# A three-layer attention kernel on eight cores: its 22 tiles in streams of 4, 4, 4, 4, 4 and 2 instead of 3, 4, 4, 4, 4 and 3

## The chip, the cores and the metric

The program runs on all 8 cores of one Trainium2 chip. Each core has its own TensorE (PE in the tables; PEld is its weight load), VectorE (DVE), ScalarE (ACT), GpSimd (POOL) and SyncE (SP, which only issues transfers here). The cores share nothing: each computes 64 of the 512 samples. The metric is the time on the device in microseconds, from the start to the end on the slowest core; lower is better.

## What is computed

A stack of three self-attention layers over 40 fields of 64 numbers per sample, with 2 heads of 64, a residual projection, ReLU and a layer norm, and at the end one number per sample:

```
def _mha(x, Wq, Wk, Wv, Wr, lnw, lnb, H, no):
    q, k, v = (heads(Wq), heads(Wk), heads(Wv))
    att = softmax(einsum('bhfd,bhgd->bhfg', q, k) / sqrt(no))
    o = einsum('bhfg,bhgd->bhfd', att, v)
    o = relu(o + einsum('bfi,oi->bfo', x, Wr))
    mu = mean(o); var = mean((o - mu) ** 2)
    return (o - mu) * rsqrt(var + LN_EPS) * lnw + lnb
...
for l in range(3): h = _mha(h, ...)
return sigmoid(h.reshape(B, -1) @ Wf.T + bf)
```

## The kernel before, in words

A tile is 3 samples, that is 120 rows of 40 fields each, and a core has 22 tiles. The tiles are grouped into six streams of 3, 4, 4, 4, 4 and 3 tiles (`STREAM_TILES`). A unit is one stream in one layer. There are 18 units, numbered 0 to 17: units 0 to 5 are layer 0, 6 to 11 layer 1, 12 to 17 layer 2. Each instruction of a unit covers all of its tiles or half of them, so its free size follows the number of tiles: a projection of keys has 480 columns for 4 tiles and 360 for 3.

Every engine runs a hand-written list of slots (`over_slots`, slots -1 to 19), and a slot works on several units at once. In slot k:

- PE: scores of unit k (`scores`, L985), keys of k+1 (`project_keys`, L919 and L922 for unit 0, L932 for the others), the attention product of k-2 (`attend`, L1014), the transpose of the normalised output that is the input of k+2 (L903), the transpose of the probabilities of k-1 (L998), values and residual of k-1 (`project_values`, L964).
- ACT: `v_hi` of k-2 (L525), the spread copies `q_hi` and `q_lo` of k+1 (L483), `y_hi` of k+1 (L507, one for each head), the variance and mean of k-3 (L555, L560), the exponential of k (L521), ReLU of k-2 (`relu`, L548, in two halves), `x_hi` of k+2 (L471), `pt_hi` of k-1 (L533, two halves).
- DVE: `v_lo` of k-2 (L715), the maximum of k (L690), the moments of k-3 (L749), the shift of k (L696), `y_lo` of k+1 (L682, one for each head), the sum of the exponentials of k (L703), batch-norm statistics of k-2 (L731), the inverse sums of k (L710), `x_lo` of k+2 (L664), `pt_lo` of k-1 (L725). In the last layer the dot products with the read-out weights come on top (L739, two tiles of each unit, all tiles of unit 17).
- POOL: the probabilities of k-1 (L399), then reciprocal deviation (L410) and normalised output (L416) of k-3.

The `_hi` and `_lo` pairs are the two fp16 parts of an fp32 value: ACT rounds, DVE subtracts. In layer 0 the pairs of `y` are made on DVE for both heads of units 0 and 1, and for one head of units 2 to 5, where PE subtracts and ACT copies the other (L941, L512). The input copy `x` (L659) is made by DVE for units 0 to 2 and by POOL (L363) for units 3 to 5.

Two PSUM facts matter. `project_values` of unit k writes the banks that `relu` of unit k-1 reads, two tiles in each bank, so the first tile of each bank waits for that ReLU (`relu_done`). `relu` is issued in two halves, tiles 0 and 1, and then the rest.

The input arrives in five transfers: stream 0 by itself from ACT's queue (L455), streams 1, 2 and 3 apart and streams 4 and 5 together from SP's queue (L312). Their borders follow `STREAM_START`.

Of the kernel before, what the change touches and what calls it, by code (L numbers as in the profile page):

```python
# [13 lines left out]
ROWS = -(-SAMPLES // SPT)  # L14

TILES = 4
STREAM_TILES = [3, 4, 4, 4, 4, 3]
STREAMS = len(STREAM_TILES)
STREAM_START = [sum(STREAM_TILES[:s]) for s in range(STREAMS)]
assert sum(STREAM_TILES) == ROWS and max(STREAM_TILES) == TILES  # L20
# [21 lines left out]
def build(nc, x, w0_qk, w0_vr, w12, ln, read_out, out):  # L42
# [7 lines left out]
    with ctx:  # L50
# [159 lines left out]
        def exists(k):  # L210
            return 0 <= k < UNITS

        def last_layer(k):
            return layer(k) == LAYERS - 1
# [40 lines left out]
        def to_centre(k):  # L255

            return [n for n in (k - 4,) if k < UNITS and exists(n) and last_layer(n)]

        def x_lo_wait(engine, k):
            if layer(k) == 0:  # L260
# [191 lines left out]
        def _(act):  # L452
# [83 lines left out]

            def relu(k, half):
                nt = tiles(k)
                of = slice(0, 2) if half == 0 else slice(2, nt)
                act.wait_ge(o_ready, 2 * k + half + 1)  # L540
                if exists(k - 2) and half == 0:

                    if last_layer(k - 2):
                        act.wait_ge(weighed_done, stream(k - 2) + 1)
                        act.wait_ge(dve_dots_done, stream(k - 2) + 1)
                    else:
                        act.wait_ge(normed_done, k - 1)
                act.activation(o_sb[:, k % 2, of, :], vr_view(1, k)[:, of, :], ACT.Relu).then_inc(relu_done, 1)  # L548
# [89 lines left out]
        def _(dve):  # L638
# [88 lines left out]
            def statistics(k):  # L727
                nt = tiles(k)
                for t in range(nt):
                    dve.wait_ge(relu_done, 2 * k + t // 2 + 1)  # L730
                    ins = dve.bn_stats(stats[:, k % 2, t, :], o_sb[:, k % 2, t, :])  # L731
                ins.then_inc(stats_done, 1)

# [126 lines left out]
        def _(pe):  # L860
# [83 lines left out]
            def project_values(k):  # L944
# [6 lines left out]
                for t in range(tiles(k)):  # L951
                    if k == UNITS - 1 and t == 0:

                        pe.wait_ge(y_lo_copied, H * UNITS)
                    elif exists(k - 1) and t % 2 == 0 and k < UNITS - 1:
                        pe.wait_ge(relu_done, 2 * (k - 1) + t // 2 + 1)
                    if l == 0:
                        xs = x_tile(x0, k, t)
                        parts = ((xs, vr_hi[:, l, :]), (xs, vr_lo[:, l, :]))
# [42 lines left out]
            def attend(k):  # L1002
# [3 lines left out]
                for a in range(2 * nt):  # L1006
# [5 lines left out]
                    at = t * 2 * D + D + h * HD  # L1012
                    for p, v in ((pt_hi, v_hi), (pt_hi, v_lo), (pt_lo, v_hi)):
                        ins = pe.matmul(vr_banks(k)[:, at:at + HD], p[:, k % 2, a, :], v[:, k % 2, t, d], start=False, stop=True, skip_group_check=True)  # L1014
                    if a in (2 * H - 1, 2 * nt - 1):
                        ins.then_inc(o_ready, 1)

            def slot(k):
# [83 lines left out]
```

## Time and profile before

| what | us |
|---|---|
| median of 2 runs | 117.43 (116.9 and 117.95) |
| profiled execution | 117.22 |
| its span on the slowest core (core 7) | 115.5 |
| spans of the eight cores | 112.2 to 115.5 |
| last instruction of DVE ends, start of the output transfer | 110.8 |

| engine | busy us of 115.5 | share |
|---|---|---|
| DVE | 104.7 | 91% |
| PE | 99.5 | 86% |
| ACT | 93.4 | 81% |
| POOL | 85.4 | 74% |
| PEld | 79.8 | 69% |

The page counts an engine as busy while one of its instructions is open. Two neighbouring instructions of DVE or ACT overlap by up to 0.1 us in the trace, so an engine without a gap is seen by starts that follow each other at once. The views used below are the busy time by stretch, the groups of instructions by shape (mean time of one), the lists of waits and the instructions in order of time. In the last the brackets tell how long the engine was idle before an instruction and who released it; short idle times are not printed, and are read from the starts and durations.

### The profile page before, as it was taken

What the parts mean: (1) busy time and instruction counts of PE and PEld (TensorE: products, weight loads), DVE (VectorE), ACT (ScalarE), POOL (GpSimd) and SP (SyncE); (2) the same over time, 40 slices, a digit from 0 to 9 for tenths busy, and PEclk for the clock granted to TensorE, in tenths of its full rate; (3) what the DMA queues carried; (4) which work ended last, traced back from release to release, by engine and by line L of the source; (5) the groups of instructions that cost most, each with busy time, mean ns of one, the idle gap of its engine ahead of it and who ended that gap; (6) DMA issues with size and microseconds to landing.
All of it is one profiled execution on the core that took longest, in us unless ns stands there. A gap on an engine that the chain in (4) does not pass through costs nothing. (4 is left out here: it accounts for less than half of the span.)

```text
span 115.5 us, 3983 instructions; the slowest of 8 cores (112.2 to 115.5 us)
## 1 busy us (share of the span) xinstructions
PE 99.5 (86%) x1412; PEld 79.8 (69%) x1412; DVE 104.7 (91%) x356; ACT 93.4 (81%) x255; POOL 85.4 (74%) x145
## 2 busy tenths in 40 slices
PE   5797999999979999999999999999999978796000
PEld 0245576877959696888889897978888857685000
DVE  5658989999999999999999999999999999899910
ACT  5349998998999989998979889989898867488300
POOL 6640589599999998989596996979997573983900
PEclk9999999999999999999999999999999999999965
DMA  3789100000000000000000000000000000000000
GB/s 82 53 150 344 60 6 0 3 9 0 0 3 6 0 6 0 0 6 0 3 6 3 0 6 0 6 0 0 6 0 6 3 3 6 0 0 0 3 0 0
DMA packets 1435, 2.23 MB, mean 19 GB/s; under 512 B 336, under 2 KB 1032, under 8 KB 1416
## 3 DMA queue, kind: packets, MB, share of 16 engines
q1 hardware_dynamic: 1336, 1.90, 7.6%
q8 instruction: 11, 0.18, 0.7%
q10 hardware_dynamic: 80, 0.09, 0.3%
q14 instruction: 8, 0.07, 0.2%
HBM read 1.99 MB, written 0.00 MB: 17 GB/s over the span
## 5 line engine op out<-in xcount | busy, mean ns | idle before, releaser
L399 POOL TENSOR_TENSOR probs<-expd,rsum_own 120x480 f32<-120x480 f32 (+1 forms) x36 | 32.5, 925 | 1.4
L410 POOL TENSOR_TENSOR rstd<-var_eps,minus_half 120x4 f32<-120x4 f32 (+1 forms) x18 | 17.2, 957 | 7.5 <-ACT var_eps L555 7.4
L985 PE MATMUL s_ps<-y_hi,q_hi 128*128 128x80 f16 x198 | 20.8, 202 | 0.9 <-issue 0.7
L507 ACT ACTIVATE y_hi<-y_ps 128x480 f16<-128x480 f32 (+1 forms) x36 | 18.5, 541 | 3.6 <-PE y_ps L932 2.3
L416 POOL TENSOR_SCALAR normed<-o_sb,neg_mean,rstd 120x128 f32<-120x128 f32 x44 | 19.3, 453 | 2.1 <-POOL rstd L410 2.1
L985 PE MATMUL s_ps<-y_lo,q_hi 128*128 128x80 f16 x198 | 20.8, 202 | 0.0
L725 DVE TENSOR_TENSOR pt_lo<-pt_ps,pt_hi 120x480 f16<-120x480 f32 (+3 forms) x25 | 19.6, 807 | 0.7 <-ACT pt_hi L533 0.5
L985 PEld LDWEIGHTS s_ps<-y_hi,q_hi 128*128 128x128 f16 x198 | 18.1, 100 | 2.6 <-ACT y_hi L507 2.0
L682 DVE TENSOR_TENSOR y_lo<-y_ps,y_hi 128x480 f16<-128x480 f32 (+1 forms) x32 | 18.2, 605 | 1.5 <-ACT y_hi L507 1.5
L985 PEld LDWEIGHTS s_ps<-y_lo,q_hi 128*128 128x128 f16 x198 | 18.1, 100 | 0.3
L533 ACT ACTIVATE pt_hi<-pt_ps 120x480 f16<-120x480 f32 (+1 forms) x36 | 17.6, 554 | 0.0
L998 PE MATMUL pt_ps<-ident,probs 120*120 120x120 f32 x132 | 16.8, 267 | 0.3
L985 PE MATMUL s_ps<-y_hi,q_lo 128*128 128x80 f16 x132 | 15.3, 202 | 0.0
L998 PEld LDWEIGHTS pt_ps<-ident,probs 120*120 120x120 f32 x132 | 14.1, 138 | 0.9 <-POOL probs L399 0.4
L1014 PEld LDWEIGHTS vr_ps<-v_hi,pt_hi 120*128 120x128 f16 x126 | 11.3, 98 | 4.8 <-issue 4.1
L731 DVE BATCH_NORM_STATS2 stats<-o_sb 120x6 f32<-120x128 f32 x66 | 14.3, 276 | 0.0
L1014 PE MATMUL vr_ps<-v_hi,pt_hi 120*128 120x64 f16 x126 | 12.8, 193 | 1.7 <-DVE v_lo L715 1.1
L985 PEld LDWEIGHTS s_ps<-y_hi,q_lo 128*128 128x128 f16 x132 | 13.2, 100 | 0.0
L1014 PE MATMUL vr_ps<-v_hi,pt_lo 120*128 120x64 f16 x126 | 12.8, 193 | 0.0
L1014 PE MATMUL vr_ps<-v_lo,pt_hi 120*128 120x64 f16 x126 | 12.8, 193 | 0.0
L964 PE MATMUL vr_ps<-vr_hi,x_hi 128*128 128x256 f16 x41 | 11.2, 273 | 1.1 <-ACT o_sb L548 0.9
L387 POOL TENSOR_TENSOR rsum_own<-rsum,in_sample 120x24 f32<-120x24 f32 (+1 forms) x18 | 4.1, 227 | 10.5 <-DVE rsum L710 10.3
(128 smaller groups left out, 304.1 us busy)
## 6 DMA issues: line engine op xcount, KB each, us to landing
w_in<-in_w SPq DMA_DIRECT2D x2, 256.0 KB, 6.8
x_t<-in_x SPq DMA_DIRECT2D x1, 420.0 KB, 6.5
x_t<-in_x SPq DMA_DIRECT2D x2, 120.0 KB, 4.9
x_t<-in_x SPq DMA_DIRECT2D x1, 240.0 KB, 5.7
read_out_in<-in_read_out SPq DMA_DIRECT2D x1, 180.5 KB, 6.7
w_qk_in<-in_w_qk SPq DMA_DIRECT2D x1, 128.0 KB, 2.4
w_vr_in<-in_w_vr SPq DMA_DIRECT2D x1, 128.0 KB, 5.3
x_t<-in_x ACTq DMA_DIRECT2D x1, 90.0 KB, 3.4
```

The source lines that it names most:

```text
L399: pool.tensor_tensor(probs[:, half * TILES:half * TILES + nt, :, :], expd[:, k % 2, own, :].rearrange("p a (s f) -> p a s f", s=1).to_broa ...
L410: pool.tensor_tensor(rstd[:, k % NORM_BUFS, 0:nt], var_eps[:, k % 2, 0:nt], minus_half[:, 0:nt], ALU.pow).then_inc(rstd_done, 1)
L416: ins = pool.tensor_scalar(normed[:, stream(k), t, :], o_sb[:, k % 2, t, :], neg_mean[:, k % 2, t:t + 1], rstd[:, k % NORM_BUFS, t:t + 1], ...
L507: act.activation(y_hi[:, h, 0:cols], y_ps[:, h * 512:h * 512 + cols], ACT.Copy).then_inc(y_hi_copied, 1)
L533: act.activation(pt_hi[:, k % 2, half * nt:(half + 1) * nt, 0:P], pt_view(k)[:, half, :, :], ACT.Copy)\
L682: dve.tensor_tensor(y_lo[:, first:end, 0:cols], y_ps[:].rearrange("p (h c) -> p h c", h=H)[:, first:end, 0:cols], y_hi[:, first:end, 0:col ...
L725: dve.tensor_tensor(lo, pt_view(k)[:, first:end, :, :], hi, ALU.subtract).then_inc(pt_lo_copied, end - first)
L731: ins = dve.bn_stats(stats[:, k % 2, t, :], o_sb[:, k % 2, t, :])
L964: ins = pe.matmul(vr_banks(k)[:, t * 2 * D:(t + 1) * 2 * D], xs, w, start=(t % 2 == 0 and m == 0), stop=(m == len(parts) - 1), skip_group_ ...
L985: ins = pe.matmul(s_ps[:, t * H * F:(t + 1) * H * F], xs, y, start=(s == 0 and m == 0), stop=(s == SPT - 1 and m == len(parts) - 1))
L998: ins = pe.transpose(pt_view(k)[:, half, a, :], probs[:, half * TILES + a, :, :].rearrange("p s f -> p (s f)"), ident[0:P, 0:P])
L1014: ins = pe.matmul(vr_banks(k)[:, at:at + HD], p[:, k % 2, a, :], v[:, k % 2, t, d], start=False, stop=True, skip_group_check=True)
```

## The change

The six streams get 4, 4, 4, 4, 4 and 2 tiles. In each layer unit 0 (6, 12) grows from 3 to 4 tiles, and unit 5 (11, 17) shrinks from 3 to 2. Nothing else of the work or of its order is changed; no transfer is added or moved in its queue. The first transfer carries 480 columns instead of 360 (64 partitions, 120 KB instead of 90), the last input transfer 6 tiles instead of 7. The code that halves a unit is made fit for 2 tiles: its ReLU is halved into one and one tile, and both halves wait for the whole attention product.

```
-STREAM_TILES = [3, 4, 4, 4, 4, 3]
+STREAM_TILES = [4, 4, 4, 4, 4, 2]
...
+        def halved_at(k):
+
+            return min(2, tiles(k) - 1)
+
+        def half_of(k, t):
+            return 0 if t < halved_at(k) else 1
...
-                of = slice(0, 2) if half == 0 else slice(2, nt)
-                act.wait_ge(o_ready, 2 * k + half + 1)
+                of = slice(0, halved_at(k)) if half == 0 else slice(halved_at(k), nt)
+
+                act.wait_ge(o_ready, 2 * k + (half if nt > 2 else 1) + 1)
...
-                    dve.wait_ge(relu_done, 2 * k + t // 2 + 1)
+                    dve.wait_ge(relu_done, 2 * k + half_of(k, t) + 1)
...
-                        pe.wait_ge(relu_done, 2 * (k - 1) + t // 2 + 1)
+                        pe.wait_ge(relu_done, 2 * (k - 1) + half_of(k - 1, min(t + 1, tiles(k - 1) - 1)) + 1)
...
-                    if a in (2 * H - 1, 2 * nt - 1):
+                    if a in (halved_at(k) * H - 1, 2 * nt - 1):
```

Three places show what this does to the lists of instructions. The first is DVE at the start of the program (units 0 and 1), before:

```order
L659 TENSOR_TENSOR x<-x_t,x 64x360
L669 SCALAR_TENSOR_TENSOR a_lo<-vr_ps,a_hi 128x256
L682 TENSOR_TENSOR y_lo<-y_ps,y_hi 128x360 x2
L659 TENSOR_TENSOR x<-x_t,x 64x480
L690 TENSOR_REDUCE smax<-s_ps 120x6
L696 TENSOR_TENSOR shifted<-s_ps,smax 120x240
```

The same place on DVE now:

```order
L667 TENSOR_TENSOR x<-x_t,x 64x480
L677 SCALAR_TENSOR_TENSOR a_lo<-vr_ps,a_hi 128x256
L690 TENSOR_TENSOR y_lo<-y_ps,y_hi 128x480 x2
L667 TENSOR_TENSOR x<-x_t,x 64x480
L698 TENSOR_REDUCE smax<-s_ps 120x8
L704 TENSOR_TENSOR shifted<-s_ps,smax 120x320
```

The order is the same; every instruction of unit 0 is a third larger.

The second is ACT in slot 11, where the last unit of layer 1 (unit 11) meets the first of layer 2 (unit 12), before:

```order
L525 ACTIVATE v_hi<-vr_ps 120x512
L483 ACTIVATE q_hi<-x_hi 128x9x40
L483 ACTIVATE q_lo<-x_lo 128x9x40
L507 ACTIVATE y_hi<-y_ps 128x360 x2
L555 ACTIVATE var_eps<-mean_var 120x4
L560 ACTIVATE neg_mean<-mean_var 120x4
L521 ACTIVATE expd<-shifted 120x240
L548 ACTIVATE o_sb<-vr_ps 120x256 x2
L471 ACTIVATE x_hi<-xt_ps 127x480
L533 ACTIVATE pt_hi<-pt_ps 120x4x120 x2
```

ACT in slot 11 now:

```order
L532 ACTIVATE v_hi<-vr_ps 120x512
L490 ACTIVATE q_hi<-x_hi 128x12x40
L490 ACTIVATE q_lo<-x_lo 128x12x40
L514 ACTIVATE y_hi<-y_ps 128x480 x2
L563 ACTIVATE var_eps<-mean_var 120x4
L568 ACTIVATE neg_mean<-mean_var 120x4
L528 ACTIVATE expd<-shifted 120x160
L556 ACTIVATE o_sb<-vr_ps 120x256 x2
L478 ACTIVATE x_hi<-xt_ps 127x480
L540 ACTIVATE pt_hi<-pt_ps 120x4x120 x2
```

The copies for unit 12 grow from 3 to 4 tiles, and the exponential of unit 11 shrinks from 3 to 2.

The third is the end of DVE's list (units 15 to 17), before:

```order
L715 SCALAR_TENSOR_TENSOR v_lo<-y_ps,v_hi 120x384
L725 TENSOR_TENSOR pt_lo<-pt_ps,pt_hi 120x3x120 x2
L749 BN_AGGR mean_var<-stats 120x2 x4
L739 SCALAR_TENSOR_TENSOR dot_terms,dots<-o_sb,wf_scaled 120x128 x2
L731 BN_STATS stats<-o_sb 120x6 x4
L749 BN_AGGR mean_var<-stats 120x2 x4
L731 BN_STATS stats<-o_sb 120x6 x3
L769 SCALAR_TENSOR_TENSOR centred_dots<-mean_var,wf_sum,dots 120x4 x2
L749 BN_AGGR mean_var<-stats 120x2 x3
L777 TENSOR_TENSOR neg_z<-centred_dots,rstd 120x4 x2
L739 SCALAR_TENSOR_TENSOR dot_terms,dots<-o_sb,wf_scaled 120x128 x5
```

The end of DVE's list now:

```order
L723 SCALAR_TENSOR_TENSOR v_lo<-y_ps,v_hi 120x256
L733 TENSOR_TENSOR pt_lo<-pt_ps,pt_hi 120x2x120 x2
L757 BN_AGGR mean_var<-stats 120x2 x4
L747 SCALAR_TENSOR_TENSOR dot_terms,dots<-o_sb,wf_scaled 120x128 x2
L739 BN_STATS stats<-o_sb 120x6 x4
L757 BN_AGGR mean_var<-stats 120x2 x4
L739 BN_STATS stats<-o_sb 120x6 x2
L777 SCALAR_TENSOR_TENSOR centred_dots<-mean_var,wf_sum,dots 120x4 x2
L757 BN_AGGR mean_var<-stats 120x2 x2
L785 TENSOR_TENSOR neg_z<-centred_dots,rstd 120x4 x2
L747 SCALAR_TENSOR_TENSOR dot_terms,dots<-o_sb,wf_scaled 120x128 x4
```

The work on unit 17 is smaller everywhere, and DVE has one dot product less: the first unit of the layer gives one more tile to POOL and ACT instead, since DVE takes two tiles of it as before.

## Rows read from the trace of the kernel before

**Rows 1.** Busy time by stretch, core 7 (columns named in the first line).

```profile
core 7: us, PE busy (x) PEld busy (x) DVE busy (x) ACT busy (x) POOL busy (x), PEclk, DMA share, GB/s
3.00:9.00 6.00, 5.29 (x32) 2.31 (x33) 3.51 (x8) 2.85 (x7) 3.09 (x5) 1.00 0.83 110
53.00:92.00 39.00, 39.00 (x625) 33.97 (x622) 38.94 (x124) 35.61 (x95) 32.01 (x54) 1.00 0.01 3
```

**Rows 2.** DVE at the start: start us, us, instruction, idle before.

```profile
4.78 0.53 DVE L659 TENSOR_TENSOR x<-x_t,x 64x360 f16<-64x360 f32 x1 [0.72 <-ACT x L466]
7.05 0.97 DVE L682 TENSOR_TENSOR y_lo<-y_ps,y_hi 128x360 f16<-128x360 f32 x2 [1.29 <-ACT y_hi L507]
8.97 0.41 DVE L690 TENSOR_REDUCE smax<-s_ps 120x6 f32<-120x240 f32 x1 [0.26 <-PE s_ps L985]
10.06 1.22 DVE L682 TENSOR_TENSOR y_lo<-y_ps,y_hi 128x480 f16<-128x480 f32 x2 [0.24 <-ACT y_hi L507]
```

**Rows 3.** PE at the start, in order of time.

```profile
5.45 0.76 PE L919 MATMUL y_ps<-x,a_hi 128*128 128x360 f16 x2 [0.42 <-DVE x L659]
6.00 0.81 PE L922 MATMUL y_ps<-x,a_lo 128*128 128x360 f16 x2
6.60 1.49 PE L865 MATMUL pt_ps<-zeros 128*128 128x512 f16 x3
8.12 0.20 PE L985 MATMUL s_ps<-y_hi,q_hi 128*128 128x80 f16 x1
```

**Rows 4.** DVE's groups by shape: count, busy us, mean ns, idle before.

```profile
L682 DVE TENSOR_TENSOR y_lo<-y_ps,y_hi 128x480 f16<-128x480 f32 x21 | 12.9, 648 | 0.2 <-ACT y_hi L507 0.2
L682 DVE TENSOR_TENSOR y_lo<-y_ps,y_hi 128x360 f16<-128x360 f32 x11 | 5.3, 522 | 1.3 <-ACT y_hi L507 1.3
L725 DVE TENSOR_TENSOR pt_lo<-pt_ps,pt_hi 120x960 f16<-120x960 f32 x8 | 9.2, 1146 | 0.3 <-ACT pt_hi L533 0.2
L725 DVE TENSOR_TENSOR pt_lo<-pt_ps,pt_hi 120x720 f16<-120x720 f32 x3 | 2.7, 902 | 0.0
L739 DVE SCALAR_TENSOR_TENSOR dot_terms<-o_sb,wf_scaled 120x128 f32<-120x128 f32 x13 | 3.0, 278 | 0.0
```

**Rows 5.** ACT's groups by shape.

```profile
L507 ACT ACTIVATE y_hi<-y_ps 128x480 f16<-128x480 f32 x24 | 13.2, 572 | 2.0 <-PE y_ps L932 1.4
L507 ACT ACTIVATE y_hi<-y_ps 128x360 f16<-128x360 f32 x12 | 5.3, 479 | 1.6 <-PE y_ps L932 0.9 <-PE y_ps L922 0.6
```

**Rows 6.** ACT in slot 11, in order of time.

```profile
64.06 0.60 ACT L525 ACTIVATE v_hi<-vr_ps 120x512 f16<-120x512 f32 x1 [0.33 <-PE vr_ps L964]
65.49 0.93 ACT L507 ACTIVATE y_hi<-y_ps 128x360 f16<-128x360 f32 x2
67.83 1.05 ACT L533 ACTIVATE pt_hi<-pt_ps 120x480 f16<-120x480 f32 x2
```

**Rows 7.** DVE in slot 11, in order of time.

```profile
69.02 1.15 DVE L725 TENSOR_TENSOR pt_lo<-pt_ps,pt_hi 120x960 f16<-120x960 f32 x1
```

**Rows 8.** ACT in slot 5, in order of time.

```profile
34.58 0.21 ACT L555 ACTIVATE var_eps<-mean_var 120x4 f32<-120x4 f32 x1 [0.17 <-DVE mean_var L749]
```

**Rows 9.** PE from slot 7 on: values of unit 6.

```profile
46.22 0.27 PE L964 MATMUL vr_ps<-vr_hi,x_hi 128*128 128x256 f16 x1
46.33 0.27 PE L964 MATMUL vr_ps<-vr_lo,x_hi 128*128 128x256 f16 x1
```

**Rows 10.** DVE's last part, in order of time.

```profile
100.39 0.40 DVE L703 TENSOR_REDUCE ssum<-expd 120x6 f32<-120x240 f32 x1 [0.35 <-ACT expd L521]
105.19 0.37 DVE L749 BATCH_NORM_AGGREGATE mean_var<-stats 120x2 f32<-120x6 f32 x4
109.61 0.28 DVE L777 TENSOR_TENSOR neg_z<-centred_dots,rstd 120x4 f32<-120x4 f32 x2
```

**Rows 11.** POOL's last part, in order of time.

```profile
105.94 1.01 POOL L410 TENSOR_TENSOR rstd<-var_eps,minus_half 120x4 f32<-120x4 f32 x1 [2.31 <-ACT var_eps L555]
107.59 1.86 POOL L410 TENSOR_TENSOR rstd<-var_eps,minus_half 120x4 f32<-120x4 f32 x2
```

## The prediction, made before the changed kernel ran

> **What bounds the kernel now.** I read the busy time by stretch first. From 53 to 92 us DVE is busy 38.94 of 39.00 us, ACT 35.61 and POOL 32.01, and PE shows 39.00 [rows 1]. A busy PE is not PE at its peak, but DVE has no gap worth a name in these six and a half slots: the middle is bound by DVE. The groups by shape say what DVE's work costs for a tile: `y_lo` takes 648 ns for 480 columns and 522 ns for 360, so 126 ns for a tile and head; `pt_lo` 1146 against 902 ns, 244 ns for a tile [rows 4]. The number of instructions and of tiles in a layer stays the same, and these costs rise linearly, so nearly all of DVE's sum is untouched by another division of the 22 tiles. What can change is the time in which DVE stands still. The order of time shows it in two places: at the start, 0.72, 1.29, 0.26 and 0.24 us before the first four groups of unit 0 and 1 [rows 2], and little at the end, 0.35 us before the sums of unit 17 [rows 10]. After its last `neg_z` at 109.61 us only a short chain and the output transfer follow, and the change doesn't touch them.
>
> **Part 1, DVE's own work.** Three differences survive in the sum. In layer 0 DVE makes `y_lo` for both heads of unit 0 (+2 tiles and heads) and for one head of unit 5 (-1): +0.13 us [rows 4]. The input's low half of unit 0 is made by DVE, that of unit 5 by POOL: 0.53 us for 360 columns [rows 2], and with the slope of `y_lo` +0.13. DVE loses one of 13 dot products of 278 ns [rows 4], which overlap, so I count -0.21. Together +0.05 us.
>
> **Part 2, the start.** DVE waits there for a chain that is all unit 0, and each link gets 4 tiles instead of 3:
> - The first transfer brings 120 KB instead of 90. At the 110 GB/s that all queues together moved from 3 to 9 us [rows 1], 30 KB are 0.28 us; if it is hidden by other latency, 0. I take 0.15.
> - ACT's rounding copy of the input: the slope of its `y_hi`, 572 against 479 ns [rows 5], gives +0.09.
> - The first key projections: four matmuls of 360 columns are issued from 5.45 to 6.60 us, 0.29 us each [rows 3]. In proportion, 120 more columns are 0.10 each, and three of them stand before the first head is ready: +0.28 (if only the part that depends on columns grows, at least 0.15).
> - ACT's `y_hi` of the first head: +0.09. The idle time of 1.29 us grows by these two.
> - The scores: 18 matmuls start at 8.12 us and DVE's maximum at 8.97 [rows 2, 3]; less 0.20 for the last one that is 0.036 each, and six more are +0.22. DVE's other work beside it does not grow, so the 0.26 us grow by this.
> - The 0.24 us before `y_lo` of unit 1 [rows 2] shrink by about 0.14, since maximum and shift of unit 0 now last longer.
>
> Sum of DVE's new idle time: 0.15 + 0.09 + 0.28 + 0.09 + 0.22 - 0.14 = 0.69 us. Bounds: 0.4 (transfer hidden, projection at 0.15) to 0.85. The rest by which the first slots get longer is DVE's own work on the larger unit 0, which it has not to do for unit 5 and 17. What hides the larger unit 0 on POOL (probabilities, input copies) is ACT's queue in slots 1 and 2; if that cover fails, some 0.3 us come on top.
>
> The Trainium skill ("DMA: Bandwidth & Descriptors", section "Anatomy of one DMA") puts a transfer at about 2.0 us plus its bytes at 436 GB/s, for the software path; as an estimate 30 KB more would be 0.07 us, and the sum would be 0.08 lower than with my 0.15. No row shows a transfer by itself.
>
> **Part 3, where the layers meet.** In slot 11 DVE works on the small unit 11 while ACT already prepares the large unit 12. ACT goes without a pause from `v_hi` at 64.06 us, which had waited 0.33 us for PE, to the end of `pt_hi` at 67.83 + 1.05 = 68.88 [rows 6]. DVE starts `pt_lo` from it at 69.02 [rows 7], so the margin is 0.14, or 0.10 without the handover. Now:
> - ACT's run gets longer: `q_hi`, `q_lo` and two `y_hi` of one more tile at 0.093 each [rows 5] are +0.37, the exponential with one less about -0.06: +0.31.
> - It starts later, since PE feeds it and is continuous from 46.22 us on. Until then PE has three more value matmuls of unit 6 at 0.11 [rows 9], +0.33, some 0.17 for the larger attention of unit 6, and 0.30 less for the keys of unit 11: +0.20. The values of unit 6 now wait for both halves of the ReLU of unit 5 instead of the first: +0.1. Together +0.3.
> - DVE comes later too. For unit 6 `pt_lo` is +0.24 [rows 4] and `v_lo` about +0.13, for unit 11 maximum, shift and sum about -0.24: +0.13.
>
> ACT's run then ends 0.3 + 0.31 - 0.13 - 0.10 = 0.38 us too late, and DVE waits 0.4. Where layer 0 meets layer 1, in slot 5, PE is not continuous and ACT's run holds an idle time of 0.17 us before `var_eps` [rows 8], which takes up part of the same growth; I take 0.1 there. Bounds for both together: 0 (PE's lead is larger than I think) and 1.0 (0.5 each, the late start counted at both).
>
> Here a rule speaks against my term. PE is 39.00 of 39.00 us busy from 53 to 92 us, its weight loads 33.97, or 87% [rows 1]. The Trainium skill ("Perfetto Trace Analysis", section "Identifying the Most-Contended Engine") says that matmul busy time is a bad measure for TensorE and weight load time a better one. By that PE has 13% in hand, would catch up 0.3 us within a slot, and the sum would be 0.3 to 0.5 lower. The row with 0.33 us of ACT waiting for PE [rows 6] speaks for a PE without slack, so I keep the term.
>
> **Part 4, the end.** It looks like the place where a smaller last stream pays: all that unit 17 does is shorter. But DVE is working nearly all of the time between 105.19 and its last `neg_z` [rows 10]; what is taken from unit 17 has been done earlier for unit 12. Only idle time can be saved, and 0.35 us is all there is in one piece (maybe -0.1). Against it stands POOL: its chain of reciprocal deviations runs from 105.94 to 107.59 + 1.86 = 109.45 us [rows 11], 0.16 before DVE's last product. From the moments at 105.19 DVE will need about 0.5 us less (statistics 0.2, dot 0.2, moments 0.1), POOL only 0.15, so POOL comes level with DVE or ends up to 0.2 later. I take 0 for the end, between -0.2 and +0.3.
>
> **Sum.** 0.05 + 0.69 + 0.5 + 0 = +1.2 us. The profiled execution took 117.22 us (115.5 in its span, 1.7 around it), so 118.4. That is 0.2 below what the median of the two runs, 117.43, would give.
>
> **The rivals.**
> - *The start alone.* The meeting of the layers costs nothing, by the rule above or because PE's lead is larger. 117.22 + 0.05 + 0.69 = 118.0. For it: no idle time on DVE is printed between 25 and 92 us except in one or two places. Against it: the margin of 0.10.
> - *The end decides (faster).* If DVE's stretch at the end is not its own bound but each step waits just long enough for unit 17, then the chain of unit 17 counts: scores 0.3, maximum, shift, exponential and sum 0.3, probabilities 0.4, transposes and `pt_hi` 0.3, statistics and dot 0.4, in all -1.7 us. With half of the start's cost hidden (+0.4) that is 115.9. It decides from the point at which DVE has more than 1 us of idle time after 98 us; the 0.35 us [rows 10] speak against it.
> - *Offsets, no change.* The start costs 0.4, the end gives 0.2, the middle nothing: 117.4.
> - *A gap that is paid twice (slower).* DVE waits for ACT at `pt_lo`, `v_lo` then comes late, PE's attention product and so ReLU and the next values wait, and PE, which has no slack of its own, never catches up. Each meeting would cost some 1.2 us (0.4 seen three times, by DVE, PE and ACT in turn): 2.4 + 0.7 = 3.1, so 120.3. It decides from a gap of about 0.5 us on DVE, the point at which it outlasts PE's lead.
>
> **How the numbers follow.** Forecast (118.1 to 119.2) 0.45; the start alone 0.2; the end decides 0.1; offsets 0.1; paid twice 0.15. Predicted 118.4. The range leaves out the end's case and the far half of the last one: 116.9 to 119.9. About 2% is what a measurement of this kernel tells from no change: faster means under 115.1, slower over 119.8. Faster takes a quarter of the end's case, 0.03; slower most of the last one, 0.12; the rest, 0.85, is within 2%.
>
> **What would show it.** In the changed profile DVE's idle time before unit 0's `y_lo` is near 1.66 us and before its maximum near 0.48. From 25 to 98 us DVE has new gaps only at `y_lo` of unit 12 and `pt_lo` of unit 10, and smaller ones a layer earlier. The last `neg_z` waits for POOL by at most 0.2 us. DVE's busy total is unchanged within 0.2. I am wrong if the start costs less than 0.3 (the larger unit is hidden), if DVE waits over 1 us in total in the middle, or if DVE's idle time after 98 us shrinks by more than it had.

## The result, and the profile after

The changed kernel took 118.8 us (median of 11 runs, 117.35 to 119.33), the kernel before 116.89 us on the same chip (median of 10, 116.51 to 117.95). The ratio is 1.0105, with a 95% interval of 1.0058 to 1.0153; it is taken over fast runs alone, and three of the 11 are slow (119.13 us and more, with cores at a lower clock), which lifts the 118.8. So the change costs some 1.2 us (0.7 to 1.8) and not the 1.9 between the two medians, and it is within 2%. The profiled execution took 118.99 us.

The page gives the span and the busy times of the slowest core, core 2:

```profile
span 117.3 us, 3983 instructions; the slowest of 8 cores (114.4 to 117.3 us)
PE 100.7 (86%) x1412; PEld 79.9 (68%) x1412; DVE 105.9 (90%) x354; ACT 92.9 (79%) x257; POOL 85.4 (73%) x145
```

The span of the slowest core grew by 1.8 us, from 115.5. The median of the eight cores' spans grew by a little more, from 112.9 to 114.9 us, so a typical core lost 2.0 us. Why the slowest core lost less than that is not shown; it is the core that the scatter between the cores picks. DVE's busy time is 105.9 us, where it had been 104.7. That is not in the forecast, which had it unchanged within 0.2. The window by stretch, as [rows 1]:

```profile
3.00:9.00 6.00, 4.92 (x16) 1.66 (x17) 3.38 (x7) 2.98 (x6) 3.11 (x5) 1.00 0.78 144
53.00:92.00 39.00, 38.92 (x598) 33.45 (x597) 38.42 (x121) 35.15 (x95) 32.52 (x54) 1.00 0.01 3
```

From 53 to 92 us DVE is now busy 38.42 of 39.00 us, where it was busy 38.94. So it stands still for half a microsecond more in these slots, while PE hardly does.

**Start.** DVE on core 2 in order of time, as [rows 2]:

```profile
4.77 0.65 DVE L667 TENSOR_TENSOR x<-x_t,x 64x480 f16<-64x480 f32 x1 [0.71 <-ACT x L473]
7.56 1.22 DVE L690 TENSOR_TENSOR y_lo<-y_ps,y_hi 128x480 f16<-128x480 f32 x2 [1.69 <-ACT y_hi L514]
10.25 0.49 DVE L698 TENSOR_REDUCE smax<-s_ps 120x8 f32<-120x320 f32 x1 [0.78 <-PE s_ps L993]
11.26 1.22 DVE L690 TENSOR_TENSOR y_lo<-y_ps,y_hi 128x480 f16<-128x480 f32 x2
```

The idle time before `y_lo` went from 1.29 to 1.69 us, the one before the maximum from 0.26 to 0.78, and the 0.24 before the second `y_lo` is gone.

**Whole run, by stretch.** One core against another would mix in their scatter, so this table holds the median over the eight cores of each stretch, read from the starts of DVE's instructions (and PE's first score). The medians of parts need not add up to the median of the whole.

| stretch (us) | before | after | difference |
|---|---|---|---|
| start of the input copy of unit 0 | 4.17 | 4.54 | +0.37 |
| from it to `y_lo` of unit 0 | 2.28 | 2.79 | +0.51 |
| to the first score | 1.08 | 1.32 | +0.24 |
| to the first maximum | 1.01 | 1.21 | +0.20 |
| first to last maximum ("middle") | 89.56 | 91.09 | +1.53 |
| last maximum to last `neg_z` ("tail") | 11.08 | 10.41 | -0.67 |
| last `neg_z` to `y_out` | 1.09 | 1.19 | +0.10 |
| start of `y_out` | 110.56 | 112.53 | +1.97 |

Smaller work on unit 17 comes after the last maximum, so part of the middle's +1.53 has to come back in the tail. The starts of DVE's instructions on core 4 of both kernels, added up between first and last maximum, split the +1.54 us there: 0.76 is a longer distance from `x_lo` to the `pt_lo` behind it (a wait, `x_lo` itself did not get longer), 0.12 is the one `centred_dots` in this stretch, and the rest, 0.66, is nearly all DVE's own work on one more tile (`pt_lo` 0.26, statistics 0.19, `v_lo` 0.13 and small ones).

**Middle.** The list of DVE's groups by line on core 2 shows the wait (idle before, and its releasers, at the end of a row):

```profile
L733 DVE TENSOR_TENSOR pt_lo<-pt_ps,pt_hi 120x480 f16<-120x480 f32 (+2 forms) x25 | 19.6, 808 | 1.2 <-ACT pt_hi L540 0.8
L777 DVE SCALAR_TENSOR_TENSOR centred_dots<-mean_var,wf_sum,dots 120x4 f32<-120x4 f32 (+1 forms) x6 | 2.5, 436 | 0.0
```

In the same list of the kernel before, core 7, these two rows read:

```profile
L725 DVE TENSOR_TENSOR pt_lo<-pt_ps,pt_hi 120x480 f16<-120x480 f32 (+3 forms) x25 | 19.6, 807 | 0.7 <-ACT pt_hi L533 0.5
L769 DVE SCALAR_TENSOR_TENSOR centred_dots<-mean_var,wf_sum,dots 120x4 f32<-120x4 f32 (+1 forms) x6 | 1.9, 333 | 0.0
```

The wait for `pt_hi` is in several slots, small in each. In the median of the cores `pt_lo` starts later after `x_lo` than without a wait by 0.20 us in slot 8, 0.18 in slot 9, 0.22 in slot 10 and 0.31 in slot 13. Before the change it was 0.15 in slot 9, 0.04 in slot 13 and next to nothing elsewhere, so the new waits are in slots 8, 10 and 13. DVE in these, core 2, in order of time (the first gap is read from the rows: 54.73 + 0.61 = 55.34, and `pt_lo` starts at 55.45):

```profile
54.73 0.61 DVE L672 TENSOR_TENSOR x_lo<-xt_ps,x_hi 127x480 f16<-127x480 f32 x1
55.45 1.16 DVE L733 TENSOR_TENSOR pt_lo<-pt_ps,pt_hi 120x960 f16<-120x960 f32 x1
...
65.67 0.61 DVE L672 TENSOR_TENSOR x_lo<-xt_ps,x_hi 127x480 f16<-127x480 f32 x1
66.42 1.16 DVE L733 TENSOR_TENSOR pt_lo<-pt_ps,pt_hi 120x960 f16<-120x960 f32 x1
...
82.03 1.16 DVE L733 TENSOR_TENSOR pt_lo<-pt_ps,pt_hi 120x960 f16<-120x960 f32 x1 [0.23 <-ACT pt_hi L540]
```

Two such instructions without a wait overlap by up to 0.1 us, so each of these gaps costs some 0.1 more than it shows. ACT in the same stretch waits for PE, at the start of its run and at `y_hi`:

```profile
55.56 0.60 ACT L532 ACTIVATE v_hi<-vr_ps 120x512 f16<-120x512 f32 x1 [0.23 <-PE vr_ps L972]
57.45 1.18 ACT L514 ACTIVATE y_hi<-y_ps 128x480 f16<-128x480 f32 x2 [0.32 <-PE y_ps L940]
82.17 0.60 ACT L532 ACTIVATE v_hi<-vr_ps 120x512 f16<-120x512 f32 x1 [0.27 <-PE vr_ps L972]
```

In slot k PE works on units k-2 to k+2. In layer 1 of the changed kernel slot 8 is the only one in which all five have 4 tiles, and slot 14 is its like in the last layer; the kernel before has no such slot in these layers. Its scores begin at 49.58 us, and those of the next unit at 55.36:

```profile
49.58 0.20 PE L993 MATMUL s_ps<-y_hi,q_hi 128*128 128x80 f16 x1
...
55.36 0.20 PE L993 MATMUL s_ps<-y_hi,q_hi 128*128 128x80 f16 x1
```

That is 5.78 us for the slot, and no idle time is printed in it; slot 14, with the same sizes, takes 5.78 too. In the kernel before, slots 8 and 14 (one unit of 3 tiles) both take PE 5.61 us, slots 9 and 15 both 5.68. From maximum to maximum DVE took 5.82 us for slot 8, against 5.42 before. How much of it is DVE's own work the first experiment shows: 5.5.

**End.** DVE on core 2, as [rows 10], with POOL as [rows 11]:

```profile
103.08 0.32 DVE L711 TENSOR_REDUCE ssum<-expd 120x4 f32<-120x160 f32 x1 [0.20 <-ACT expd L528]
107.42 0.37 DVE L757 BATCH_NORM_AGGREGATE mean_var<-stats 120x2 f32<-120x6 f32 x4
109.67 0.73 DVE L777 SCALAR_TENSOR_TENSOR centred_dots<-mean_var,wf_sum,dots 120x4 f32<-120x4 f32 x2
111.78 0.38 DVE L785 TENSOR_TENSOR neg_z<-centred_dots,rstd 120x4 f32<-120x4 f32 x2
```

```profile
108.54 1.01 POOL L417 TENSOR_TENSOR rstd<-var_eps,minus_half 120x4 f32<-120x4 f32 x1 [2.63 <-ACT var_eps L563]
109.51 0.72 POOL L433 TENSOR_TENSOR weighed<-o_sb,wf_scaled 120x256 f32<-120x256 f32 x1
110.19 1.70 POOL L417 TENSOR_TENSOR rstd<-var_eps,minus_half 120x4 f32<-120x4 f32 x2
```

From the moments to the last `neg_z` it is now 111.78 - 107.42 = 4.36 us against 109.61 - 105.19 = 4.42 before [rows 10]. DVE has 0.5 us less to do there, and got 0.06 of it. The pair of `centred_dots` takes 0.73 us; before the change it took 0.34:

```profile
107.63 0.34 DVE L769 SCALAR_TENSOR_TENSOR centred_dots<-mean_var,wf_sum,dots 120x4 f32<-120x4 f32 x2
```

### The profile page after: what moved, and what is told of

It reads as the page before. It is cut to its first block and busy times, and to the rows that moved or that the text cites. A ratio compares the mean times of both kernels' runs of the same rounds, so it can differ in the third digit from the quotient of the medians.

```text
span 117.3 us, 3983 instructions; the slowest of 8 cores (114.4 to 117.3 us)
## 1 busy us (share of the span) xinstructions
PE 100.7 (86%) x1412; PEld 79.9 (68%) x1412; DVE 105.9 (90%) x354; ACT 92.9 (79%) x257; POOL 85.4 (73%) x145
## 5 line engine op out<-in xcount | busy, mean ns | idle before, releaser
L733 DVE TENSOR_TENSOR pt_lo<-pt_ps,pt_hi 120x480 f16<-120x480 f32 (+2 forms) x25 | 19.6, 808 | 1.2 <-ACT pt_hi L540 0.8
L1006 PE MATMUL pt_ps<-ident,probs 120*120 120x120 f32 x132 | 17.7, 269 | 0.8 <-DVE pt_lo L733 0.4
L532 ACT ACTIVATE v_hi<-vr_ps 120x512 f16<-120x512 f32 (+1 forms) x17 | 9.9, 584 | 3.1 <-PE vr_ps L972 3.0
```

The costliest lines, as they stand in the source:

```text
L532: act.activation(v_hi[:, k % 2, 0:tiles(k), :], vr_view(0, k), ACT.Copy, scale=1.0 / P_SCALE)\
L733: dve.tensor_tensor(lo, pt_view(k)[:, first:end, :, :], hi, ALU.subtract).then_inc(pt_lo_copied, end - first)
L1006: ins = pe.transpose(pt_view(k)[:, half, a, :], probs[:, half * TILES + a, :, :].rearrange("p s f -> p (s f)"), ident[0:P, 0:P])
```

## The experiments

My theory after reading the two traces was this. The start costs what was forecast. The middle is lost because PE, in a slot whose units all have 4 tiles, needs longer than DVE (theory P); and the end gives back less than unit 17 saves, because of `centred_dots`. The rivals for the middle were ACT's own run being too long (theory A), the last unit's size, and the first unit's size.

**Less work for PE.** In both kernels the product of `q_lo` is left out of the scores of layers 1 and 2, a third of their matmuls.

```
-                            parts = ((x_h, hi), (x_h, lo), (x_l, hi))
+                            parts = ((x_h, hi), (x_h, lo))
```

> The changed kernel, but layers 1 and 2 leave out the third product of the scores (the low part of q), so PE does 132 matmuls less (12 or so a slot, 0.43 us for 4 tiles); DVE, ACT and POOL do the same as in the changed kernel. The stretch from DVE's maximum of unit 0 to that of unit 17 lasts 91.1 us in the changed kernel and 89.6 before, of which 0.6 is DVE's own larger work before unit 17 is dealt with. Theory P (PE is the bound in slots in which all units have 4 tiles, 5.78 us against 5.6 for DVE): the waits of pt_lo in slots 8, 9, 10 and 13 vanish and the stretch falls to 90.2 or below. Theory A (ACT has too much to do there by itself): it stays within 0.2 of 91.1.

> The same products left out of the kernel before, as a control. Theory P: there PE was hardly the bound, so the stretch from the maximum of unit 0 to that of unit 17 falls by at most 0.3 from 89.6, and the difference to the changed kernel with the same cut is 0.6 to 0.7, DVE's own work. Theory A: the difference stays 1.5.

Measured: 116.59 us for the changed kernel with the cut, and 117.01 us for the kernel before with it, one run each, on a chip where seven runs of the kernel before took 114.83 to 117.79 us. These times are too few to say that either cut kernel is faster, so the traces are used. The middle fell from 91.09 to 90.29 us in the changed kernel (just short of the 90.2 that theory P asked for), and from 89.56 to only 89.37 in the one before. So 0.6 us of the change's extra in the middle hang on PE. The waits before `pt_lo` in slots 8 and 9 are gone (0.20 and 0.18 us), that in slot 13 fell from 0.31 to 0.11. Slot 8 takes DVE 5.51 us now, against PE's 5.78 with all its products: that is the excess of PE. It was there before the change too, in slots 8 and 9, where PE takes 5.61 and 5.68 us and DVE, with the cut, 5.39 and 5.46; but only one wait of 0.15 us came of it, in slot 9. That PE lives there on a lead from smaller units, which five large ones use up, is argued and not measured.

The wait in slot 10 stayed at 0.22 us. In the cut kernel ACT stands still there for DVE's own `mean_var`, and then goes on without a printed pause to `pt_hi`. ACT of core 3, and DVE beside it:

```profile
62.57 0.20 ACT L563 ACTIVATE var_eps<-mean_var 120x4 f32<-120x4 f32 x1 [0.86 <-DVE mean_var L757]
64.30 1.04 ACT L540 ACTIVATE pt_hi<-pt_ps 120x480 f16<-120x480 f32 x2
```

```profile
64.74 0.60 DVE L672 TENSOR_TENSOR x_lo<-xt_ps,x_hi 127x480 f16<-127x480 f32 x1
65.47 1.16 DVE L733 TENSOR_TENSOR pt_lo<-pt_ps,pt_hi 120x960 f16<-120x960 f32 x1
```

So PE does not set this wait. DVE has the small unit 11 in its `y_lo` in this slot, and ACT the large unit 12 in its `x_hi`: it is the small unit meeting the large one, and with 3 tiles in unit 11 the same wait is 0.08 us or nothing (two divisions below). What is left between the two cut kernels is 0.92 us, more than the 0.6 to 0.7 expected; DVE's own work (0.66), this wait (0.22) and the longer `centred_dots` (0.12) account for it. The latter stayed at 0.78 us on seven cores; on core 4 alone it fell between two instructions of POOL and took 0.23.

**Less work for ACT.** The changed kernel without ACT's copy of `q_lo`.

```
-                for buf, q in ((x0, q_hi),) if layer(k) == 0 else ((x_hi, q_hi), (x_lo, q_lo)):
+                for buf, q in ((x0 if layer(k) == 0 else x_hi, q_hi),):
```

> The changed kernel, but ACT leaves out the spread copy q_lo in layers 1 and 2 (0.5 us a slot for 4 tiles); PE still multiplies with the zeros that lie there. Theory P: ACT waits for PE's keys instead, and the stretch stays within 0.3 of 91.1. Theory A: it falls to 90.3 or below.

Measured: 119.19 us (one run), the middle at 91.11 us as before the cut, though ACT's busy time fell from 92.9 to 88.4 us. The row of `pt_lo` on its slowest core:

```profile
L733 DVE TENSOR_TENSOR pt_lo<-pt_ps,pt_hi 120x480 f16<-120x480 f32 (+2 forms) x25 | 19.6, 811 | 1.2 <-ACT pt_hi L540 0.8
```

DVE's idle time before `pt_lo` is still 1.2 us, and the releaser's name is still ACT's. The wait in slot 8 is as long as before the cut (0.20 us), so there ACT passes the lateness on and does not make it. Theory A falls for the middle as a whole. For slot 10 the cut says little, as the copy left out stands ahead of the point at which ACT waits for `mean_var`.

**The last unit back to 3 tiles, the tile for it taken from the fifth.**

```
-STREAM_TILES = [4, 4, 4, 4, 4, 2]
+STREAM_TILES = [4, 4, 4, 4, 3, 3]
```

> Streams of 4, 4, 4, 4, 3, 3: the start of the changed kernel (unit 0 of 4 tiles), but the end of the one before. My theory of the start: DVE's maximum of unit 0 comes 1.2 us later than before, as in the changed kernel, of which 0.7 is new idle time of DVE. Theory P: four units of 4 in a row instead of five, so the middle costs about half of the changed kernel's 0.9 us. Total 117.9 against 116.9 before. If the 2-tile stream were the cause of all, it would be 117.0.

Measured: 117.74 us (median of 5, 116.22 to 119.22; before 114.83 to 117.79 in 7 runs), too scattered for a ratio, so only its trace is used. The start is that of the changed kernel (input copy to `y_lo` 2.80 us), the middle 90.08 us and the tail 10.65. Work moves between middle and tail with the sizes, so their sum is the fairer figure: 100.64 us before, 101.50 in the changed kernel, 100.73 here. With four 4-tile units in a row, as before the change, and 3 tiles in unit 11, nearly all of the excess is gone, where half of it was expected to stay. `pt_lo` waits in slot 13 (0.28 us) and not in slots 8 to 10; with the end of the run it is 0.5 us in all.

**The small streams in the middle, and the first two small.** Both leave the start as it was and end on a unit of 4 tiles.

```
-STREAM_TILES = [4, 4, 4, 4, 4, 2]
+STREAM_TILES = [3, 4, 4, 3, 4, 4]
```

> Streams of 3, 4, 4, 3, 4, 4: the start of the kernel before, and never more than two or three 4-tile units in a row. Theory P (PE is the bound where all units of a slot have 4 tiles): no wait of pt_lo above 0.1 us in the middle; DVE's sum of waits from slot 2 to 17 is at or below that of the kernel before. The last unit has 4 tiles, so the part from DVE's maximum of unit 17 to its last neg_z, 11.08 us before and 10.41 in the changed kernel, rises by its own DVE work of 0.85 us to 11.9, and the middle falls by as much. Total: within 0.3 of before. A theory by which the end is worth what unit 17's own chain takes would give +1.2.

```
-STREAM_TILES = [4, 4, 4, 4, 4, 2]
+STREAM_TILES = [3, 3, 4, 4, 4, 4]
```

> Streams of 3, 3, 4, 4, 4, 4: start of the kernel before for unit 0. Theory P: units 2 to 5 are four of 4 in a row in each layer, the middle costs 0.3 to 0.5 us of new waits as in the sizes 4, 4, 4, 4, 3, 3. The start: DVE's maximum of unit 0 comes as before (y_lo to scores 1.07 us, input to y_lo 2.28). The last neg_z comes within 0.3 to 0.7 us later than before.

Measured: 117.7 us (median of 4; before 116.67, median of 7), ratio 1.0121 with an interval of 1.0037 to 1.0206, for 3, 4, 4, 3, 4, 4, where a time within 0.3 us of before was expected; and 117.58 us (one run) for 3, 3, 4, 4, 4, 4. In both the start is as before (2.27 and 2.31 us from input copy to `y_lo`). Their middle, 88.58 and 88.54 us, is shorter than that of before, since more of the work lies behind the last maximum. Their tails are 12.71 and 12.39 us against 11.08. A fourth tile in unit 17 is about 1.1 us of DVE's work behind its maximum (shift and sum 0.2, `pt_lo` 0.24, `v_lo` 0.13, statistics 0.22, moments 0.1, dot product 0.21). The tails grew by 1.6 and 1.3 us. The rest is waiting: between its last maximum and last `neg_z` DVE is idle 1.27 and 1.08 us, before the change 0.69. The new waits that were expected in the middle of the second, with its four large units in a row, did not come: the distance from `x_lo` to `pt_lo` is that of before. DVE of the first of the two at its end, core 6:

```profile
100.27 0.48 DVE L711 TENSOR_REDUCE ssum<-expd 120x8 f32<-120x320 f32 x1 [0.47 <-ACT expd L528]
101.73 1.16 DVE L733 TENSOR_TENSOR pt_lo<-pt_ps,pt_hi 120x960 f16<-120x960 f32 x1 [0.19 <-ACT pt_hi L540]
104.02 0.69 DVE L723 SCALAR_TENSOR_TENSOR v_lo<-y_ps,v_hi 120x512 f16<-120x512 f32 x1 [0.54 <-ACT v_hi L532]
```

The wait before `v_lo`, 0.54 us here, and the same on seven of the eight cores, has a printed counterpart in neither kernel of the pair. So from 3 to 4 tiles the chain of unit 17 comes through, while from 3 to 2 it had already been hidden.

**No long row of large units.** Units 0, 1, 3 and 4 of each layer have 4 tiles.

```
-STREAM_TILES = [4, 4, 4, 4, 4, 2]
+STREAM_TILES = [4, 4, 3, 4, 4, 3]
```

> Streams of 4, 4, 3, 4, 4 and 3 tiles: unit 0 is large as in the changed kernel, but no more than two 4-tile units follow each other within a layer, and the last unit has 3 tiles as before. If the start and the row of large units are two separate losses, the start is the changed kernel's (input copy to y_lo 2.8 us, scores to maximum 1.2 or more in the median of the cores; before 2.28 and 1.01), and the stretch from the first to the last maximum is near the 89.56 us of before or up to 0.5 less, with no wait of DVE at pt_lo over 0.15 us (changed kernel 91.09). The end is that of before (last maximum to last neg_z 11.1 us). In all about 117.5 to 117.9 us. If a large first unit of each layer is what makes the middle wait, the middle is 90.1 or more and the time 118.3.

Measured: 116.89 us (median of 10), before 116.28 (median of 19), ratio 1.0039 with an interval of 0.999 to 1.0087. The start is that of the changed kernel: 2.79, 1.32 and 1.16 us for the three stretches from the input copy to the first maximum. The middle is 89.12 us and the tail 11.01, as expected; the time came out below the 117.5 to 117.9 expected, with the kernel before at 116.28 on this chip. This is the kernel that keeps the start's loss and drops the middle's: on core 4 the distance from `x_lo` to `pt_lo` is only 0.17 us more than before, where the change had 0.76, and `centred_dots` in the middle takes 0.35 us, where it had taken 0.66 before the change and 0.78 after it. DVE on its slowest core:

```profile
L733 DVE TENSOR_TENSOR pt_lo<-pt_ps,pt_hi 120x480 f16<-120x480 f32 (+3 forms) x25 | 19.6, 807 | 0.7 <-ACT pt_hi L540 0.6
L777 DVE SCALAR_TENSOR_TENSOR centred_dots<-mean_var,wf_sum,dots 120x4 f32<-120x4 f32 (+1 forms) x6 | 1.6, 283 | 0.0
```

The first unit of each layer is as large here as in the changed kernel, so a large unit 6 or 12 alone does not make the middle wait. This division takes away two things at once, the slots with five large units and the 2-tile unit in front of a large one. The cut of PE's products tells them apart: of the 0.76 us of new waits before `pt_lo`, 0.22 (slot 10) belong to the small unit meeting the large one. The rest is in slots 8 and 13, but for some 0.1 us; PE sets the one in slot 8 wholly and the one in slot 13 mostly.

**The ReLU of a 2-tile unit in one instruction** (the change issues two of one tile each).

```
...
+                if nt == 2 and half == 1:
+                    return
-                of = slice(0, halved_at(k)) if half == 0 else slice(halved_at(k), nt)
+                of = slice(0, nt if nt == 2 else halved_at(k)) if half == 0 else slice(halved_at(k), nt)
...
-                act.activation(o_sb[:, k % 2, of, :], vr_view(1, k)[:, of, :], ACT.Relu).then_inc(relu_done, 1)
+                act.activation(o_sb[:, k % 2, of, :], vr_view(1, k)[:, of, :], ACT.Relu).then_inc(relu_done, 2 if nt == 2 else 1)
```

> The changed kernel with the ReLU of a 2-tile unit as one instruction instead of one and one tile. My step: the values of units 6 and 12 wait for both halves, 0.1 us too late; one instruction ends 0.1 earlier, so the stretch from the maximum of unit 0 to that of unit 17 shrinks from 91.09 by 0.1 to 0.2 (twice a layer border, PE and ACT each 0.1). If the wait is not on the path, it shrinks by under 0.05.

Measured: 118.5 us (one run); the middle 91.01 us, 0.08 less where 0.1 to 0.2 was expected (0.06 of it in the wait of slot 13), the tail the same. The halving is only a small part of the time.

**Another order at the end.** The sums of unit 16 ahead of the centring.

```
+                    moments(two)
+                    sum_dots(k - 3)
                     centre_dots(k - 5)
                     centre_dots(k - 4)
-                    moments(two)
                     scale_dots(k - 5)
                     scale_dots(k - 4)
-                    sum_dots(k - 3)
```

> The changed kernel, but at the very end DVE makes the two dot products of unit 16 before it centres those of units 12 and 13 instead of after. In the changed kernel the two centrings took 0.73 us while POOL's product weighed ran (0.34 before, when it did not). Theory C (DVE and POOL hinder each other on these instructions): the pair takes 0.35 to 0.4 and the part from DVE's maximum of unit 17 to the last neg_z falls from 10.41 to about 10.05. If the length has another cause, it stays at 10.4.

Measured: 118.12 us (one run). DVE and POOL at its end, core 7:

```profile
111.08 0.44 DVE L747 SCALAR_TENSOR_TENSOR dot_terms<-o_sb,wf_scaled 120x128 f32<-120x128 f32 x1
...
111.67 0.34 DVE L777 SCALAR_TENSOR_TENSOR centred_dots<-mean_var,wf_sum,dots 120x4 f32<-120x4 f32 x2
...
113.28 0.16 DVE L785 TENSOR_TENSOR neg_z<-centred_dots,rstd 120x2 f32<-120x2 f32 x1 [0.26 <-POOL rstd L417]
```

```profile
110.64 0.74 POOL L433 TENSOR_TENSOR weighed<-o_sb,wf_scaled 120x256 f32<-120x256 f32 x1
111.32 1.85 POOL L417 TENSOR_TENSOR rstd<-var_eps,minus_half 120x4 f32<-120x4 f32 x2
```

The pair of `centred_dots` is back at 0.34 us, as it should be if `weighed` makes it long. The 0.35 us less in the tail that were expected with it did not come: the dot product that now runs beside `weighed` takes 0.44 us instead of 0.28, and the last `neg_z` waits 0.26 us for POOL's `rstd`. Tail and end together are 11.74 us, in the changed kernel 11.60. With DVE freed, POOL's chain ends last.

**A warmer TensorE at the start.** Two more idle products (`warm_up(4)` instead of `warm_up(2)`, ahead of the first keys), in the changed kernel and in the one before. They concern something that the forecast had not thought of, told below.

```
-                    warm_up(2)
+                    warm_up(4)
```

> The changed kernel with four instead of two idle warm-up products on TensorE between the first weights and the first keys. In the changed kernel four cores (0, 2, 5, 7) run the first scores of unit 0 at 0.067 us each and four at 0.036, and core 0, the last with its keys, had stood 0.76 us before them. If this pause is what keeps TensorE slow, the 24 scores follow each other at 0.036 us on nearly all cores, the time from first score to maximum is 1.2 us on all (changed kernel up to 1.79), and the slowest core gains 0.3 to 0.6 us: 118.3. If the pace does not depend on it, the scatter stays and the keys come up to 0.4 us later where the input is there early: 118.8 to 119.2.

> The same two extra idle warm-up products in the kernel before (cores 0, 1, 2 and 6 run the first scores at 0.067 us each there). If the pause before the first keys sets the pace, first score to maximum is 1.0 us on all cores (before up to 1.40), and the time is 0.2 to 0.4 us less than before. If not, it is the same or 0.2 us more.

Measured: 119.06 us (median of 4, 116.92 to 119.33) for the changed kernel, too scattered for a ratio; and 116.6 us (median of 10) for the one before, ratio 1.003 with 0.9964 to 1.0095, so no gain. In both, 6 of 8 cores or more now run the first scores at 0.036 us each, and the time from first score to first maximum fell (from 1.21 to 1.06, and from 1.01 to 0.84 us). But the first keys start later, and the time from input copy to `y_lo` rose from 2.79 to 3.44 and from 2.28 to 3.20 us. PE on core 1 of the first:

```profile
4.18 1.89 PE L873 MATMUL pt_ps<-zeros 128*128 128x512 f16 x4
5.86 1.01 PE L927 MATMUL y_ps<-x,a_hi 128*128 128x480 f16 x2
```

The four idle products occupy PE until 5.86 us, past the time at which the input is there. The gain of 0.15 to 0.17 us behind the first score was paid for with 0.65 and 0.92 us ahead of it.

No division of the tiles that ran is shown to be faster than 3, 4, 4, 4, 4 and 3.

## Why the prediction was right, and where it was not

The time forecast was 118.4 us, the profiled execution took 118.99 and the median is 118.8; the ratio, worked on the 117.22 us from which the sum was made, gives 118.45. That they meet so closely is in part luck: the forecast is a sum of what every core loses, and the sum of the terms was too low by what the two traces show. The time goes by the slowest core, which lost less than the others. For the median core the steps that they resolve come to about 2.0 us, where the forecast had 1.2: some 0.6 for the start, 0.9 for the middle and 0.6 for the end, less 0.1 of DVE's own work. Two terms were too small, the middle by 0.4 and the end by 0.6.

- **Part 1, DVE's own work (+0.05).** Right for the work: about +0.65 in the middle, -1.1 in the tail, and 0.12 and 0.25 us at the start for the copy and the two `y_lo`, which add up to about -0.1. But DVE's busy time, forecast as unchanged within 0.2, rose by 1.1 us on the median core (104.7 to 105.8). More than half of that is `centred_dots`, from 1.9 to 2.5 us for six, which did no more work but took longer.
- **Part 2, the start (+0.69 of idle time).** Right, but for the size of its first term. The idle time before `y_lo` was forecast at 1.66 and is 1.69. From input copy to `y_lo` the stretch grew by 0.51 us; the copy itself (0.12) and the keys and `y_hi` (0.28 + 0.09) make 0.49. The scores took 0.20 more for 0.22 forecast. The idle time before the maximum, forecast at 0.48, is 0.78 on core 2; 0.48 is what a core with fast first scores shows (four of the eight). The transfer term was too small rather than too large: over the five profiles with a first transfer of 90 KB the input copy starts at 4.22 us on average (medians of cores, 4.09 to 4.51), over the eight with 120 KB at 4.46 (4.32 to 4.68). That is 0.24 us, near the 0.28 of the bound and not at 0.15. The Trainium skill ("DMA: Bandwidth & Descriptors", section "Anatomy of one DMA") would by its rate have made it 0.07; the starts speak against the smaller figure, with a scatter as large as the difference.
- **Part 3, where the layers meet (+0.5, "so I keep the term").** The step that failed, in its place and for the larger part in its condition, and low in its size. There is no gap at slot 11 (`pt_lo` of unit 10) nor at slot 5, and none before `y_lo` of unit 12. The new waits are in slots 8, 10 and 13, and with some 0.1 us elsewhere they are 0.76 us (core 4), with 0.12 of `centred_dots` on top: 0.9 where 0.5 was forecast. That DVE waits for ACT's `pt_hi` was right. The case that I had worked out, the small unit meeting the large one on ACT, is there, one slot earlier than forecast (slot 10) and 0.22 us long. What I had not counted is how long PE needs for a slot: 5.78 us when all five units have 4 tiles, against 5.5 of DVE's own work. With five large units in a row there is one such slot in each of the last two layers, where there had been none. Leaving out ACT's copy changed nothing (91.11 us), leaving out PE's products gave 0.8 us in the changed kernel and 0.2 in the one before, and breaking up the row, with 3 tiles in the last unit, gave back the whole excess.
- **The rule against this term.** The Trainium skill ("Perfetto Trace Analysis", section "Identifying the Most-Contended Engine") names the share of weight loads as a better measure of TensorE than matmul busy time; it was 87% [rows 1] and is 33.45 of 39.00 us, 86%, now. By it PE would have caught up. The runs decide for a PE without slack in the large slots, at a share of 86% over the whole stretch: with a third of the score products left out, slot 8 fell from 5.82 to 5.51 us.
- **Part 4, the end (0).** Too low; the loss lies beyond the bound of +0.3. I had argued that DVE is its own bound there, and that what is taken from unit 17 was done earlier for unit 12. DVE's own saving of 1.1 us behind the last maximum was therefore needed to pay for unit 12's extra work. Tail and end gave only 0.57 of it. The missing half microsecond is `centred_dots`: 0.39 in its pair and 0.10 in the single one ahead of it. The step that failed is to count an instruction at its old duration when its neighbour on POOL moves; that was a term of +0.5. POOL came level with DVE as forecast: its last `rstd` ends at 110.19 + 1.70 = 111.89 us, and the last `neg_z` starts at 111.78 and takes 0.38 instead of 0.28, which is the last 0.1.

Of the rivals, "the start alone" (118.0) falls, since the middle did lose, and so does "the end decides": DVE's idle time at the end was small before and after. "Offsets" is excluded by the ratio's lower end. "Paid twice" would have needed a gap of half a microsecond; the largest printed is 0.23. My own bound for being wrong, over 1 us of waiting in the middle, was nearly reached: the waits before `pt_lo` there come to 0.95 us.

## What to carry to other kernels

When units of different size go through a hand-written pipeline, compute each engine's time for a slot from the sizes of all the units that it touches in it, and compare the engines slot by slot: an engine with slack on average can be the bound where several large units meet, and a smaller unit placed between them gives the slack back. Too small a unit beside a large one makes a wait of its own. A larger first unit costs its whole chain, link by link, and that can be read off the trace before; a smaller last one saves only what nothing else was hiding. Sums of an engine's own work assume that its instructions take as long as before, and short ones that run beside another engine may not.

## What was not expected of the hardware

**A short DVE instruction can last until POOL's is done.** `centred_dots` works on 4 columns. With two of them in 0.34 us at 107.63 in the kernel before, it is a matter of 0.2 us. In other places one took up to 0.80 us, and each time it ends with what POOL runs: in all the traces of this case every one of them that took over 0.3 us, 231 in number, ends within 0.03 us of the end of a `probs` or `weighed`. In the changed kernel, core 2, DVE first and then POOL:

```profile
95.97 0.80 DVE L777 SCALAR_TENSOR_TENSOR centred_dots<-mean_var,wf_sum,dots 120x4 f32<-120x4 f32 x1
...
101.60 0.58 DVE L777 SCALAR_TENSOR_TENSOR centred_dots<-mean_var,wf_sum,dots 120x4 f32<-120x4 f32 x1
```

```profile
96.00 0.75 POOL L433 TENSOR_TENSOR weighed<-o_sb,wf_scaled 120x256 f32<-120x256 f32 x1
...
100.22 1.94 POOL L406 TENSOR_TENSOR probs<-expd,rsum_own 120x480 f32<-120x480 f32 x2
```

The first ends at 96.77 us and `weighed` at 96.75, the second at 102.18 and `probs` at 102.16. In the pair of the end, 109.67 us, the first of the two falls in `weighed`, which ends at 110.23. The same holds for the kernel before, where the one at 93.02 us took 0.66. Statistics, moments and shifts kept their durations within 0.05 us in all places, and `centred_dots` beside POOL's `rstd` stayed at 0.20 to 0.23. What the rows show is that the length follows the phase between the two engines; the reordered end above moved `weighed` off the pair and brought it back to 0.34 us. The dot products of 128 columns do it too, though less (0.44 instead of 0.28 us). These two kinds read all their inputs from SBUF, while the shifts have their large input in PSUM (`s_ps`) and the statistics have only one; that this is the reason was not tested.

**TensorE's first work at half pace.** The first 18 or 24 scores of unit 0 follow each other at 0.036 us on some cores and start at 0.067 on others, nearly twice that, while the granted clock reads 1.00 for this stretch, the upper of its two levels (2.4 GHz), in the profiles of both kernels [rows 1]. Before the change the slow cores were 0, 1, 2 and 6, after it 0, 2, 5 and 7. From first score to first maximum such a core took 1.17 to 1.40 us with 3 tiles, against 0.84 on the others, and 1.36 to 1.79 with 4, against 1.06; that is a good part of the scatter from core to core in the start. Two neighbouring scores on core 2 in the changed kernel, 0.06 us apart:

```profile
8.92 0.26 PE L993 MATMUL s_ps<-y_lo,q_hi 128*128 128x80 f16 x1
8.98 0.27 PE L993 MATMUL s_ps<-y_hi,q_hi 128*128 128x80 f16 x1
```

A pause before the first keys doesn't explain it: in the changed kernel core 0 stood still there for 0.76 us and was slow, core 4 for 0.33 and was fast, and in the kernel before cores 4 and 7 had the longest pauses (0.64 and 0.42 us) and were fast. With two more idle products ahead of the keys nearly all cores were fast. What decides it on the others stays open.
